# Splitting the adjacency in whole chunks with two buffers, in place of half chunks with four

## The diff under test

The split instructions cover whole chunks of four steps, 2048 columns instead of 1024, and there are two buffers instead of four, so `adj_hi` and `adj_lo` keep their sizes. The last chunk of a block has three steps: its first two are one part, the short last step is another. The counts on `lo_made` and `part_contracted` follow: 21 parts a block instead of 40.

```diff
-SUB = 2
-SUBS = CH // SUB
-SPLIT = 4
+SPLIT = 2
...
+PARTS = NCH + 1
+
+
 def parts_of(g):
 
-    return [(g * SUBS + i, range(i * SUB, min((i + 1) * SUB, steps_of(g % NCH)))) for i in range(SUBS)]
+    k, c = divmod(g, NCH)
+    if c < NCH - 1:
+        return [(k * PARTS + c, range(CH))]
+    return [(k * PARTS + c, range(LAST_STEPS - 1)), (k * PARTS + c + 1, range(LAST_STEPS - 1, LAST_STEPS))]
+
+
+def parts_through(g):
+
+    return parts_of(g)[-1][0] + 1
...
-        adj_hi = sb("adj_hi", [P, SPLIT, SUB * IB], F32R)
-        adj_lo = sb("adj_lo", [P, SPLIT, SUB * IB], F32R)
+        adj_hi = sb("adj_hi", [P, SPLIT, CH * IB], F32R)
+        adj_lo = sb("adj_lo", [P, SPLIT, CH * IB], F32R)
...
-                    sp.wait_ge(lo_made, (g - RAW + 1) * SUBS)
+                    sp.wait_ge(lo_made, parts_through(g - RAW))
...
             def relu(k):
                 w = width_of(k)
-                act.wait_ge(part_contracted, NCH * SUBS * (k + 1))
+                act.wait_ge(part_contracted, PARTS * (k + 1))
```

More of the change, by code:

```diff
@@ L73 @@
 OWN_CHUNKS = OWN_BLOCKS * NCH
-assert LAST_STEPS % SUB == 1 and LAST_ROWS <= COPY and BITS == 2 * CH and -(-STEPS // PART_STEPS) == ITEM_PARTS and OWN == OWN_BLOCKS * OWN_TPB and RING == 2 * PART_STEPS and LAST_W == 2 * P + LAST_ROWS
+assert LAST_STEPS > 1 and LAST_ROWS <= COPY and BITS == 2 * CH and -(-STEPS // PART_STEPS) == ITEM_PARTS and OWN == OWN_BLOCKS * OWN_TPB and RING == 2 * PART_STEPS and LAST_W == 2 * P + LAST_ROWS
 def width_of(k):
```

## What the kernel has to compute

```python
def _L0_gnn_ref(user_feat, item_feat, adj, W_item, b_item, W_user, b_user):
    h = item_feat @ W_item.T + b_item
    b = user_feat @ W_user.T + b_user
    return jax.nn.relu(adj @ h + b)

def _L1_gnn_ref(h, adj, W, a):
    Wh = h @ W
    Wh1 = Wh @ a[:OUT_DIM, :]
    Wh2 = Wh @ a[OUT_DIM:, :]
    e = jax.nn.leaky_relu(Wh1 + Wh2.T, negative_slope=ALPHA)
    attention = jax.nn.softmax(jnp.where(adj > 0, e, NEG_INF), axis=1)
    h_prime = attention @ Wh
    return jax.nn.elu(h_prime)

x = _layernorm(x + _L0_gnn_ref(x, item_feat, adj, W_item, b_item, W_user, b_user))
x = _layernorm(x + _L1_gnn_ref(x, adj, W, a))
```

## Where the time went without the edit

| what | value |
|---|---|
| median time of 3 runs (range) | 1375.07 us (1373.85 to 1376.31) |
| profiled execution, span | 1366.1 us |
| TensorE, VectorE, ScalarE busy over the span | 95%, 90%, 72% |
| 200 to 300 us (mask made): TensorE, VectorE, ScalarE busy | 94.1, 95.4, 91.3 us |
| 200 to 300 us: busy share of the DMA engines, rate | 0.99, 327 GB/s |
| cast, 128x544 | 39 of them, mean 645 ns |
| subtraction, 128x544 | 39 of them, mean 740 ns |
| ScalarE waited for TensorE to free a split buffer | 252.9 us in all |

### Profiler output for the unedited kernel

One profiled execution on the slowest core, in us unless ns is written; L12 is line 12 of the kernel. 1 busy time (PEld: TensorE's weight loads), 2 busy tenths in 40 slices (PEclk: granted clock), 3 DMA queues, 4 the chain that ended last, 5 costly groups with the idle time before them and its releaser, 6 DMA issues.

```text
span 1366.1 us, 16419 instructions; the slowest of 8 cores (1362.7 to 1366.1 us)
## 1 busy us (share of the span) xinstructions
PE 1304.6 (95%) x5570; PEld 999.2 (73%) x5570; DVE 1223.4 (90%) x1632; ACT 988.0 (72%) x1172; POOL 193.3 (14%) x127
## 2 busy tenths in 40 slices
PE   5889999999999999999999999999999999999995
PEld 5656666766776777777777777777777777777773
DVE  4999999999988989899899898989999999999887
ACT  3888898999867766767767676767676767676653
POOL 2440202020120202020202020202020201102010
PEclk9999999999999999999999999999999999999998
DMA  8979999999999999999999999999999999999740
GB/s 250 323 243 311 320 337 320 338 326 342 326 341 330 320 322 320 323 313 330 308 327 322 324 306 336 304 337 304 336 314 325 309 331 311 327 314 321 247 147 19
DMA packets 63876, 416.82 MB, mean 305 GB/s; under 512 B 7246, under 2 KB 9264, under 8 KB 17584
## 3 DMA queue, kind: packets, MB, share of 16 engines
q1 hardware_dynamic: 63792, 415.77, 92.4%
HBM read 415.11 MB, written 0.64 MB: 304 GB/s over the span
## 4 chain that ended last, share of the span: by engine, by line
PE 66%; DMA 13%; DVE 11%; issue 5%; ACT 4%; SPq 0%; DVEq 0%; ACTq 0%
PE bank L442 17%; PE bank L437 17%; PE bank L438 17%; PE bank L488 12%; DMA area_r<-in_adj 12%; DVE adj_lo L555 8%; ACT adj_hi L836 2%; PE bank L473 1%; ACT mask_out L843 1%; PE bank L461 1%; DMA area_x<-in_item_t 1%; DVE nibble L579 1%; DVE halves L566 1%; DVE prob L693 0%; PE bank L411 0%
## 5 line engine op out<-in xcount | busy, mean ns | idle before, releaser
L836 ACT CAST adj_hi<-area_r 128x1024 fp32r<-128x1024 f32 (+2 forms) x800 | 790.0, 1018 | 334.9 <-PE bank L442 252.9
L555 DVE TENSOR_TENSOR adj_lo<-area_r,adj_hi 128x1024 fp32r<-128x1024 f32 (+1 forms) x780 | 920.6, 1218 | 106.5 <-ACT adj_hi L836 93.4
L437 PE MATMUL bank<-adj_hi,h_hi 128*128 128x512 f32 (+1 forms) x1560 | 624.0, 401 | 7.3 <-ACT adj_hi L836 7.0
L438 PE MATMUL bank<-adj_hi,h_lo 128*128 128x512 f32 (+1 forms) x1560 | 599.3, 385 | 0.0
L442 PE MATMUL bank<-adj_lo,h_hi 128*128 128x512 f32 (+1 forms) x1560 | 483.5, 391 | 20.8 <-DVE adj_lo L555 19.0
L442 PEld LDWEIGHTS bank<-adj_lo,h_hi 128*128 128x128 f32 x1560 | 282.5, 188 | 108.3 <-DVE adj_lo L555 56.8
L437 PEld LDWEIGHTS bank<-adj_hi,h_hi 128*128 128x128 f32 x1560 | 293.2, 188 | 74.0 <-ACT adj_hi L836 11.3
L438 PEld LDWEIGHTS bank<-adj_hi,h_lo 128*128 128x128 f32 x1560 | 293.3, 188 | 59.1 <-issue 4.3
L399 POOL TENSOR_TENSOR x_acc<-x_acc,area_x 128x128 f32<-128x128 f32 (+1 forms) x79 | 154.0, 1950 | 1081.6 <-DVE area_x L645 1077.0
L488 PE MATMUL bank<-prob,area_x 128*128 128x512 f32 (+2 forms) x474 | 178.7, 514 | 5.4 <-DVE prob L693 4.1
L488 PEld LDWEIGHTS bank<-prob,area_x 128*128 128x128 f32 (+1 forms) x474 | 88.5, 189 | 88.7 <-issue 81.9
(11 more groups left out here) (83 smaller groups left out, 305.7 us busy)
## 6 DMA issues: line engine op xcount, KB each, us to landing
area_r<-in_adj SPq DMA_DIRECT2D x361, 1024.0 KB, 7.8
area_r<-in_adj SPq DMA_DIRECT2D x19, 768.0 KB, 6.6
area_r<-in_adj_end SPq DMA_DIRECT2D x19, 544.0 KB, 4.6
x_t<-in_x_t SPq DMA_DIRECT2D x19, 256.0 KB, 9.2
area_x<-in_item_t SPq DMA_DIRECT2D x6, 768.0 KB, 10.3
area_x<-in_item_t SPq DMA_DIRECT2D x1, 448.0 KB, 8.0
area_r<-in_adj_end SPq DMA_DIRECT2D x1, 408.0 KB, 3.3
out<-area_r SPq DMA_DIRECT2D x1, 320.0 KB
```

The costliest lines, as they stand in the source:

```text
L437: nc.tensor.matmul(acc, h_hi[:, t, :], mine, start=t == 0, stop=False)
L438: nc.tensor.matmul(acc, h_lo[:, t, :], mine, start=False, stop=False)
L555: nc.vector.tensor_tensor(low[rows, b, 0:n], raw[rows, g % RAW, lo:lo + n], adj_hi[rows, b, 0:n].bitcast(F32), ALU.subtract).then_inc(lo_m ...
L836: nc.scalar.copy(adj_hi[:, b, 0:n], raw[:, g % RAW, lo:lo + n]).then_inc(hi_made, 1)
```

## Expected

TensorE was taken to set the pace from 460 us. Some 65 layer 2 groups at 1.3 us (85 us), about +10 us in the first six blocks and 5 in the last gave 1475 us, range 1420 to 1525.

## Timing with the edit

New time over old: 1.0794, so slower.

The kernel after takes 1483.82 us (median; 1482.87 to 1484.28) against 1374.87 us before (the three runs of the table above and one more): a ratio of 1.0794, with a 95% interval of 1.078 to 1.0807. It is slower by 109 us. The span of the profiled execution grew from 1366.1 to 1481.2 us.

What follows compares the result with a forecast made beforehand.

Steps and rivals of the forecast that it cites:

- The main cause: After 460 us, TensorE setting the pace: a whole-chunk buffer's loop takes 5.6 us against 5.44 needed, so the slack is gone.
- The stall at a layer 2 step: After 460 us: weighing starts only 1.0 us before the chunk's contraction ends, so the layer 2 step waits 1.1 us.
- 65 x 1.3 = 85 us: Later blocks: some 65 groups of four chunks with a layer 2 step, each costing 1.3 us more, 85 us in all.
- The further 0.1 to 0.3 us at the following chunks: Chunks after a layer 2 step: 0.1 to 0.3 us more, so four chunks take about 14.5 us, not 13.1.
- The early blocks: First six blocks, DMA, VectorE and ScalarE all near full: saved fixed costs and lost slack roughly cancel, about +10 us.
- The narrow last block: The kernel's last, narrow block: claimed to add 5 us.
- The saved fixed costs: Cast and subtraction of 2048 columns: 0.2 us a chunk saved on both engines, neither the bound after 460 us.

## Afterwards

### Why the prediction was right, and where it was not

The prediction said slower, at 1475 us within 1420 to 1525; 1483.82 us was measured.

- **The main cause held.** It was said that TensorE sets the pace with layer 2 steps running, and that two whole-chunk buffers leave no time for VectorE's extra work. A buffer's loop was put at 5.6 us (release 0.26, cast 1.9, subtraction 2.3, low matmuls 0.9, hand-overs 0.2) where TensorE needs 5.44 for two chunks. In the trace the loop took 5.59 us (from the cast at 763.99 to that at 769.58), with a cast of 1.91 us and a subtraction of 2.29. (The 0.26 us was called the time since the last matmul was issued. The line it was read from, at 705.31 us, is the next matmul; the sum uses it rightly, as the time since the last matmul's turn ended.) From 460 to 600 us TensorE fell from 140 to 130.5 us busy. With 0.9 us of slack put back and nothing else (the high buffer released as soon as the products with it are made, instructions unchanged) the ratio to the kernel before fell from 1.079 to 1.037. With instructions of 1024 columns put back in the same two buffers, used half by half, it fell to 1.033.
- **The stall at a layer 2 step held in kind and size.** It was put at 1.1 us, because weighing starts only when the subtraction ends. The weight load at 770.16 us shows 1.11 us idle, and four of the five steps of a block wait this long; only that of chunk 6 does not.
- **The sum failed at the step "65 x 1.3 = 85 us".** This took every one of 65 layer 2 steps to cost 1.3 us. The further 0.1 to 0.3 us at the following chunks did not come, and from chunk 2 to 6 only 0.2 us were lost. By the timeline TensorE's eight small matmuls of the row products (0.9 us) come just after chunk 4 there and give chunk 6's split that much more time; this was read, not tested. So a block loses 4.6 us at its five steps, 0.9 us a step and not 1.3: 12 blocks about 57 us.
- **A term was missing: the block's end.** The lone last step, a single matmul of 80 rows, takes up one of only two buffers, so the next chunk's cast starts too late. This costs 2.6 us a block, and about 3.6 where TensorE's clock drops after the stall: about 38 us in 12 blocks, two fifths of what they lost. With the last step moved into the buffer of the two before it, and nothing else changed, the ratio fell from 1.079 to 1.050 and a block from 73.6 to 70.35 us. That the prediction came out near the measured time was in part luck: the surplus in one term stood in for the one left out.
- **The early blocks held in number, not in reason.** For the first six blocks about +10 us was forecast, with saved fixed costs and lost slack roughly cancelling; the figure was not worked out. Up to the relu of the sixth block 9.9 us were lost (432.5 to 442.3 us). With the last step moved into the buffer of the two before it this relu started at 434.6 us, so here too most of the loss was the block's end, though that run was on a chip where the kernel before is 0.4 per cent faster. The narrow last block was forecast at +5 us and lost 4.0.
- **The saved fixed costs held and bought no time after 460 us.** 0.2 us a chunk was forecast, 0.19 measured on both engines; VectorE's busy time fell by 44 us and ScalarE's by 44, but after 460 us neither set the pace.

On such a trade the Trainium skill, page Perfetto Trace Analysis, section Optimizing Scalar/DVE Operations, says that "Grouping and performing larger operations can improve throughput if the engine is saturated", and that where these engines are not saturated but cause bubbles on others, breaking instructions up may help. The traces agree with the second: VectorE was at 91% and ScalarE at 71% from 460 to 600 us, longer instructions brought bubbles to TensorE, and breaking them up again took the ratio from 1.079 to 1.033. Of the first they show only the shorter busy time; even from 200 to 300 us, where VectorE had been busy for 95.4 of 100 us, the kernel did not get faster.

The cause of the measured outcome, then: with two whole-chunk buffers the split runs too little ahead of TensorE. Removing two faults, the missing slack of 0.9 us and the buffer spent on a single step, took the ratio from 1.079 to 1.021, with two buffers and 2048-column instructions still in place. The cause of the remaining 2.1 per cent is open; most of it lies before the steps of chunk 14 (0.8 us a block) and chunk 2 (0.6 us).

### What to carry to other kernels

Fewer and larger buffers of the same total size are not the same buffering: write the loop of one buffer (release, each instruction in series, the consumer's last part) against what the consumer needs for all buffers, and ask whether the difference exceeds the longest other task that a producer slips in between. Here the fixed costs saved on engines that were not the bound bought nothing, while the longer instruction delayed the first use of its data. And look at odd-sized pieces: one step in 79 that took a whole buffer of two cost 3.2 of the 7.9 us that a block lost.

### What the runs showed of the hardware

The same idle time of TensorE did not always have the same price. At two successive block ends of the kernel after it waited 1.90 us for the cast both times; after one the granted clock stayed at 1.00, after the other it was 0.53 over 3.5 us, with matmuls 0.42 us apart. In the 12 blocks compared, every wait was 1.90 or 1.91 us, and seven were followed by a lower clock, mostly in turn: those blocks took 73.8 to 74.4 us, the others 72.9 or 73.0. With shorter waits at the same place, 1.48 us (high buffer released earlier) and 1.05 us (half-chunk instructions), or none, no block end among these 12 had a lower clock.

The length of the wait alone does not decide it. At the end of the sixth block, the last before the layer 2 steps, the kernel with half-chunk instructions waited 1.68 us, and about 2 us later its clock was at the lower level (a timeline row, then a window):

```profile
426.23 0.47 PE L466 MATMUL bank<-adj_hi,h_hi 128*128 128x512 f32 x1 [1.68 <-ACT adj_hi L865]
...
428.50:431.00 2.50, 2.50 (x8) 1.93 (x7) 2.25 (x2) 1.11 (x4) 0.00 (x0) 0.52 0.96 311
```

At the same place the kernel in which the last step shares a buffer waited 1.62 us, and the clock over the next 4 us was 1.00. The Trainium skill, page TensorE: Matmul & The Clock Gate, Part 1, says that the array's gate has a half-rate and a full-rate state and depends on how busy the engine has lately been; the 0.53 and 1.00 agree. Why one of two equal stalls is spared no run here tells.
